# A vision-transformer layer on one core: rows of score maxima moved in two halves, the first embedding started before the constants, the second stage's first loads moved into the image loop

**Profiler page.** How to read it: one execution, slowest core, us unless ns; L and a number is a source line. 1 busy time by engine, 2 the same in 40 slices (tenths; PEclk the granted TensorE clock), 3 DMA queues, 4 the chain that set the end, 5 groups by cost and what they waited for, 6 DMA issues and landing times.

```text
span 3694.3 us, 86493 instructions
## 1 busy us (share of the span) xinstructions
PE 3538.2 (96%) x30479; PEld 2654.2 (72%) x30734; DVE 3062.1 (83%) x7295; ACT 2420.7 (66%) x5698; POOL 1808.5 (49%) x2960
## 2 busy tenths in 40 slices
PE   6999999999999999999999999996999999999998
PEld 5888888888888888888888888874555555555554
DVE  6888888888888888888888888875989989989987
ACT  3777777777777777777777777773554554554553
POOL 3666766667666776667766776663001101101000
PEclk9999999999999999999999999997999999999999
DMA  3444444444444444444444444433212222222211
GB/s 99 111 112 114 116 115 112 115 111 119 113 110 115 115 119 110 113 111 119 119 104 113 117 119 104 116 88 92 69 56 79 74 59 78 73 61 78 73 44 53
DMA packets 298315, 361.65 MB, mean 98 GB/s; under 512 B 28193, under 2 KB 264993, under 8 KB 297889
## 3 DMA queue, kind: packets, MB, share of 16 engines
q1 hardware_dynamic: 297888, 356.11, 36.7%
HBM read 131.80 MB, written 53.26 MB: 50 GB/s over the span
## 4 chain that ended last, share of the span: by engine, by line
PE 77%; DVE 9%; DMA 8%; issue 3%; SPq 1%; POOL 1%; ACT 1%; another core or an unknown queue 0%; DVEq 0%; POOLq 0%; ACTq 0%
PE ps L1357 12%; PE ps L1052 11%; PE ps L1100 7%; PE ps L1087 6%; PE ps L1366 6%; PE ps L1170 5%; PE ps L1124 5%; PE ps L1139 5%; PE ps L1189 4%; DMA mx_scratch<-mxT 4%; PE ps L1179 3%; DMA qZ<-mx_scratch 3%; PE ps L1381 2%; PE ps L1373 2%; PE ps L1147 2%
## 5 line engine op out<-in xcount | busy, mean ns | idle before, releaser
L1052 PE MATMUL ps<-xb,w_tok 128*128 128x196 f32 x3072 | 684.7, 347 | 0.3 <-DVE small L766 0.3
L862 DVE TENSOR_REDUCE mx<-ps 69x2 f32<-69x396 f32 x1024 | 520.8, 557 | 147.2 <-PE ps L1179 147.2
L1357 PE MATMUL ps<-X,cn_w 128*128 128x394 f32 x1536 | 584.5, 510 | 0.4 <-issue 0.4
L558 ACT ACTIVATE p<-ps 128x394 f32<-128x394 f32 x1024 | 454.5, 499 | 122.1 <-PE ps L1100 112.0
L1052 PEld LDWEIGHTS ps<-xb,w_tok 128*128 128x128 f32 x3072 | 490.3, 191 | 0.4 <-issue 0.4
L856 DVE TENSOR_REDUCE mx<-ps 128x4 f32<-128x512 f32 x512 | 339.0, 683 | 168.7 <-remote 168.0
L538 POOL TENSOR_SCALAR ve<-mv 128x4 f32<-128x4 f32 x64 | 19.8, 310 | 920.5 <-DVE mv L921 920.5
L1357 PEld LDWEIGHTS ps<-X,cn_w 128*128 128x128 f32 x1536 | 273.9, 190 | 250.5 <-issue 94.9
L1100 PE MATMUL ps<-qZ,kT 128*128 128x396 f32 (+1 forms) x2048 | 379.4, 319 | 48.2 <-DMA qZ<-mx_scratch 46.6
L509 POOL TENSOR_TENSOR h<-h,att 128x256 f32<-128x256 f32 (+1 forms) x256 | 187.3, 752 | 410.7 <-DVE att L851 410.7
L470 POOL TENSOR_SCALAR_AFFINE_SELECT p<-p 128x512 f32<-128x512 f32 x512 | 338.0, 660 | 78.0 <-ACT p L558 60.5
(11 more groups left out here) (140 smaller groups left out, 7932.2 us busy)
## 6 DMA issues: line engine op xcount, KB each, us to landing
qZ<-qT SPq DMA_DIRECT2D x256, 396.0 KB, 5.2
xb<-in_x SPq DMA_DIRECT2D x128, 588.0 KB, 7.2
kZ<-kT SPq DMA_DIRECT2D x512, 128.0 KB, 2.7
h_scratch<-h SPq DMA_DIRECT2D x128, 128.0 KB
hl<-h_scratch SPq DMA_DIRECT2D x64, 256.0 KB
hk<-h_scratch SPq DMA_DIRECT2D x64, 256.0 KB
out<-hk SPq DMA_DIRECT2D x64, 256.0 KB
h_scratch<-h SPq DMA_DIRECT2D x128, 69.0 KB
```

Source lines behind the costliest of these rows:

```text
L558: s.activation(p0[:, i, 2 * jj:2 * jj + 2, :], ps[:, (b0, b1)[jj], 0:2 * TE].rearrange("p (a b) -> p a b", b=TE)[:, :, 0:T], ACT.Exp).then ...
L862: v.tensor_reduce(mx[:T1, 1, 4 * i + c:4 * i + 4:2], ps[:T1, SBANK[3 * i + 1 + c], 0:2 * TE].rearrange("p (a b) -> p a b", b=TE), AX.X, AL ...
L1052: mm = t_.matmul(ps[:, W[ft], 0:NP], w_tok[:, k, ft * P:ft * P + P], xb[:, par, k, :], start=k == 0, stop=k == KT - 1)
L1357: mm = t_.matmul(ps[:, 2 * c + mt, 0:N2], cn_w1[:, f, mt * P:mt * P + P], X[:, c, state(cyc), f, :], start=f == 0, stop=f == FT - 1)
```

**Timings so far.**

- time, median of 3 executions (lowest to highest): 3697.5 us (3697.17 to 3704.69)
- profiled execution: its time; its span: 3697.29 us; 3694.3 us
- busy PE (TensorE matmul): 3538.2 us, 96% of the span
- busy DVE (VectorE), ACT (ScalarE), POOL (GpSimd): 83%, 66%, 49%
- mean granted TensorE clock: 0.991 of full speed
- chain of work that ended last: PE 77%, DVE 9%, DMA 8%, issue 3%
- DMA of one image `xb<-in_x`: size, issue to landing: 588.0 KB, 7.2 us

**Task.**

```python
h = patches(x) @ W.T + b                      # 768 -> 256, then cls_tok is put in front
h = h + attn(layernorm(h))                    # 16 heads of 16, causal
#   q = rms_norm(x W_DQ W_UQ); q = [q, q W_QR];  k likewise;  softmax(q k^T / 4, causal) v;  W_O
h = h + ffn(layernorm(h))
#   gf = sigmoid(MLP3(mean over rows));  3 cycles: tf = sigmoid(MLP4(out));
#   out = out + (0.1 + 2 range (0.7 gf + 0.3 tf - 0.5)) * twist(out)
```

**Change tried.**

- The maxima are transposed, copied and sent in two halves of 8 heads. Heads 0 to 7 of image m go out in the step that computes them: `mx_transpose(m, 0)` stands between the score matmuls of the third and fourth group of four heads and writes bank 7, and its copy stands between maximum reductions on VectorE. Heads 8 to 15 go one step later, where all 16 went before. Groups 0 and 1 of `scoresT` wait for the first half only, groups 2 and 3 for the second.
- The first embedding waits only for its own weights, the first image and two cleared banks; the products of the attention weights follow it. Large clears move from VectorE to GpSimd; the feed-forward weights are loaded after the second image.
- The loads of the first feed-forward quad (`hl`) are issued in step B-2 of the image loop; its statistics and normalization stand in steps B+1 and B+2. The loads of `hk` and of the second quad stay behind the loop, in that order.
- The small net `gnet` of the first quad moves behind the first layer-1 matmuls. At the end, the two last `bases` come before the two last `update`s.

```diff
+            sp.dma_start(w_tok[:], a["w_tok"]).then_inc(s_e, 16)
             load_x(0, 0)
+            sp.dma_start(tok_bT[:], a["tok_bT"]).then_inc(s_e, 16)
+            sp.dma_start(clsT[:], a["clsT"]).then_inc(s_e, 16)
+            for dst, src in small_w:
+                sp.dma_start(dst, src).then_inc(s_w, 16)
             load_x(1, 1)
-
-            sp.wait_ge(s_cv, 1)
+            for dst, src in later_w:
+                sp.dma_start(dst, src).then_inc(s_w2, 16)
+
+            sp.wait_ge(s_cv, 3)
             sp.wait_ge(s_pwc, 5)
             for n in range(8):
                 sp.dma_start(w_qkv[HD * n:HD * n + HD, :, n, :], small[:, :, :]).then_inc(s_blk, 16)
...
+            def max_rows(m, half):
+                use = m * 2 + half + 1
+                heads = slice(half * H // 2, half * H // 2 + H // 2)
+                sp.wait_ge(mxT_ready, use)
+                sp.dma_start(mx_dram[m % 2, heads, :], mxT[:, half, :].bitcast(F32)).then_inc(mx_stored, 16)
+                sp.wait_ge(mx_stored, use * 16)
                 sp.wait_ge(qZ_loaded, m * 32 + 32)
                 for c in range(2):
                     row = c * P // 2 + 3 * HD
-                    sp.dma_start(qZ[row:row + 1, c, :, 0:T].bitcast(F32),
-                                 mx_dram[m % 2:m % 2 + 1, c:H:2, :]).then_inc(mx_loaded, 16)
+                    sp.dma_start(qZ[row:row + 1, c, 4 * half:4 * half + 4, 0:T].bitcast(F32),
+                                 mx_dram[m % 2:m % 2 + 1, heads.start + c:heads.stop:2, :])\
+                      .then_inc(mx_loaded[half], 16)
...
             def step(n, r):
                 par = 1 - r % 2
                 if there(n - 2):
-                    max_rows(n - 2)
+                    max_rows(n - 2, 1)
...
                     load_x(n + 5, 1 - r % 2)
+                if there(n - 1):
+                    max_rows(n - 1, 0)
+                if n == B - 2:
+                    for p2 in range(2):
+                        sp.wait_ge(h1_stored[p2], 16 * 8 + 1)
+                    for c in range(4):
+                        load2(hl, 0, c, hl_loaded)
 
             images(sp, step)
...
-            for c in range(4):
-                load2(hl, 0, c, hl_loaded)
             for c in range(4):
                 load2(hk, 0, c, hk_loaded)
...
+            g.memset(qkv[:], 0.0).then_inc(s_cp, 1)
+            g.memset(k2[:].bitcast(F32), 0.0).then_inc(s_cp, 1)
+            g.memset(q2[:].bitcast(F32), 0.0).then_inc(s_cp, 1)
...
+            g.memset(qZ[:].bitcast(F32), 0.0).then_inc(s_cp, 1)
...
             def step(n, r):
...
                 if there(n - 1):
                     max_first(n - 1, 2, 7)
+                    mxT_copy(n - 1, 0)
                     max_halves(n - 1, 2, 8)
...
-            def mx_transpose(m):
+            def mx_transpose(m, half):
                 for t in range(2):
                     M = TS[t]
-                    mm = t_.transpose(ps[:H, MB, t * P:t * P + M], mx[:M, t, :], ident[:M, :M])
+                    mm = t_.transpose(ps[:H // 2, MB[half], t * P:t * P + M],
+                                      mx[:M, t, half * H // 2:half * H // 2 + H // 2], ident[:M, :M])
                 mm.then_inc(mx_transposed, 1)
...
-                if i == 0:
-                    pe.wait_ge(mx_loaded, m * 32 + 32)
+                if i % 2 == 0:
+                    pe.wait_ge(mx_loaded[i // 2], m * 32 + 32)
...
                 if there(m):
                     scores_mask(m, 2)
+                    if there(o):
+                        pe.wait_ge(ctx1_ready, n - 1)
+                    pe.wait_ge(s_max, n * 12 - 6)
+                    mx_transpose(m, 0)
                     scores_first(m, 3)
                     scores_halves(m, 1 - r % 2, 3)
                 if there(x):
...
                     pe.wait_ge(qkv_ready, x * 4 + 1)
+                    if there(m):
+                        pe.wait_ge(mxT_ready, m * 2 + 1)
                     project(x, 1)
...
+            pe.wait_ge(att_ready, 2 * B)
             for c in range(4):
                 x_transpose(0, c)
-            for c in range(4):
-                pe.wait_ge(x_ready[c], 2)
-            for l in range(3):
-                for G in range(2):
-                    gnet(0, G, l)
```

More of the change, by code:

```diff
@@ L176, in build @@
         u1 = sb("u1", [P, 2, N2])
+        hl = sb("hl", [P, 4, 2, 2, D])
+        hn2 = sb("hn2", [P, 4, 4, D])
+        st2 = sb("st2", [P, 4, 4, 6])
+        ve2 = sb("ve2", [P, 4, 4])
+        rstd2 = sb("rstd2", [P, 4, 4])
         SETS = ((0, 1, 2), (3, 4, 5))
@@ L185, in build @@
         PB = ((4, 6), (4, 7))
-        MB, CB = 0, (1, 2)
+        MB, CB = (7, 0), (1, 2)
         s_w = sem("weights_loaded")
+        s_e = sem("embedding_weights_loaded")
+        s_w2 = sem("later_weights_loaded")
+        s_kz = sem("padded_k_cleared")
+        s_ff = sem("feed_forward_constants")
         s_blk = sem("qkv_blocks_loaded")
@@ L268, in build @@
         QUADS = B // 8
+        GB0 = ((5, 6), (7, 4), (5, 6))
         def phases():
@@ L291, in build @@
             (wqr[:], a["wqr"]), (wkr[:], a["wkr"]), (woT[:], a["woT"]),
+        ]
+        later_w = [
             (cn_w1[:], a["cn_w1"].rearrange("(t p) m -> p t m", p=P)),
@@ L307, in build @@
         ]
-        N_CV = 21
+        N_CV = 11
+        N_CP = 16
         N_W = 16 * len(small_w)
+        N_W2 = 16 * len(later_w)
         def images(eng, step):
@@ L347, in _ @@
             sp.wait_ge(s_cv, N_CV)
+            sp.wait_ge(s_cp, N_CP)
+            sp.wait_ge(s_kz, 1)
             def pad(dst, src, pairs_, s):
@@ L360, in max_rows, with load2 @@
                     row = c * P // 2 + 3 * HD
-                    sp.dma_start(qZ[row:row + 1, c, :, 0:T].bitcast(F32),
-                                 mx_dram[m % 2:m % 2 + 1, c:H:2, :]).then_inc(mx_loaded, 16)
+                    sp.dma_start(qZ[row:row + 1, c, 4 * half:4 * half + 4, 0:T].bitcast(F32),
+                                 mx_dram[m % 2:m % 2 + 1, heads.start + c:heads.stop:2, :])\
+                      .then_inc(mx_loaded[half], 16)
+            def load2(dst, i, c, s):
+                for t in range(2):
+                    src = h1_dram[:, t * P:t * P + TS[t], :].rearrange("(g n) p d -> g p n d", n=2)
+                    sp.dma_start(dst[0:TS[t], c, t, :, :], src[i * 4 + c]).then_inc(s[c], 16)
             def step(n, r):
@@ L510, in residual, with norm2 @@
                      .then_inc(h1_ready, 1)
+            def norm2(i, c):
+                wait(mv2_ready[c // 2], i * 8 + 4 * (c % 2) + 4)
+                g.tensor_scalar(ve2[:, c, :], mv2[:, c, :, 1], LN_EPS, None, ALU.add).then_inc(ve2_done[c // 2], 1)
+                pool.wait_ge(ve2_done[c // 2], i * 2 + c % 2 + 1)
+                g.tensor_tensor(rstd2[:, c, :], ve2[:, c, :], power[:, 0:4], ALU.pow).then_inc(rstd2_done[c // 2], 1)
             def step(n, r):
@@ L514, in step @@
                     residual(n - 3, (r + 1) % 4)
+                if n == B + 1:
+                    norm2(0, 0)
+                    norm2(0, 1)
                 if there(n):
@@ L519, in step @@
                         select(n - 2, i)
+                if n == B + 1:
+                    norm2(0, 2)
+                    norm2(0, 3)
                 if there(n):
@@ L528, in step @@
                     norm(n + 2, 1)
+            g.memset(kZ[:].bitcast(F32), 0.0).then_inc(s_kz, 1)
             pool.wait_ge(s_cv, N_CV)
-            pool.wait_ge(s_w, N_W)
             images(pool, step)
[L535 to L542, removed]
+            for i in range(1, QUADS):
                 for c in range(4):
@@ L693, in _, with gnet0 @@
                 x_copy(0, c)
-            for l in range(3):
-                for G in range(2):
-                    gnet(0, G, l)
+            def gnet0(start, l):
+                if start:
+                    for G in range(2):
+                        gnet(0, G, l)
             for i, cyc, G, oi, ocyc in phases():
                 O = 1 - G
+                start = oi < 0
                 fresh = ocyc == CYCLES - 1 and oi + 1 < QUADS
@@ L705, in _ @@
                 gelu1(i, cyc, 2 * G)
+                gnet0(start, 0)
                 if oi >= 0:
@@ L711, in _ @@
                 gelu1(i, cyc, 2 * G + 1)
+                gnet0(start, 1)
                 if oi >= 0 and ocyc == 1 and oi + 1 < QUADS:
@@ L715, in _ @@
                 gelu2(i, cyc, 2 * G)
+                gnet0(start, 2)
                 if cyc == CYCLES - 1 and i + 1 < QUADS:
@@ L726, in _ @@
             v = nc.vector
[L727 to L734, removed]
@@ L735, in _ @@
-            dve.wait_ge(s_k2, 1)
-            v.memset(k2[:, :, :, 3, 0:1].bitcast(F32), 1.0).then_inc(s_cv, 1)
             for b in W:
                 v.memset(ps[:, b, :], 0.0).then_inc(s_cv, 1)
-            dve.wait_ge(s_cv, 2)
-            v.memset(qkv[:, :, :, V, :, HD:HD + 1].rearrange("p a t h o -> p (a t) h o"), 1.0).then_inc(s_cv, 1)
-            dve.wait_ge(s_w, N_W)
```

(119 more changed lines are left out.)

53 lines of the change are left out of this document (18 added, 35 removed).

**Outcome.** New time over old: 0.9866, so faster.

The changed kernel took 3650.09 us against 3699.04 us of before, a ratio of 0.9866 with a 95% interval of 0.9849 to 0.9883. The profiled spans are 3694.3 and 3649.9 us, 44.4 us apart.

The account below looks back on a forecast made before the run. The prediction took TensorE, busy almost without gaps, as the image loop's limit. Its terms, -43 + 19 - 6 - 14 + 9 = -35 us, gave 3662 us, range 3638 to 3686.

Parts of the forecast that it names:

- main cause: Image loop: half the rows of maxima leave some 3 us earlier, the rest are needed 2.4 us later, ending waits of about 1 us.
- the start: Kernel start: embedding begins about 13 us earlier, third image's matmuls perhaps 6 us earlier, its load still behind eight w_qkv issues; -6 us.
- the stage change: Loop to feed-forward: eight chunks instead of nine must land before the first update, moving it from 2584.57 to about 2570; -14 us.
- The 4 us held back for padded keys: Image loop: part of the 46.6 us wait left for late rows or padded keys, as SyncE issues three more DMAs a step.
- The term for that wait: Image loop: of TensorE's 46.6 us wait for the rows of maxima in 50 of 128 steps, 43 us would be regained.
- The price of the second pair of transposes: Image loop: the next TensorE instruction starts 0.15 us after the added pair, so 128 steps pay 19 us.
- The early load of the first feed-forward quad: Four chunks, 13 us of DMA, ahead of the second maxima and padded keys stall TensorE once; +9 us.
- The feared loss: Score stretch: transposes wait for VectorE and ScalarE, 0.5 us each step (64 us), about 3727 us; chance of slower 0.05.

**Why the prediction was right, and where its terms were off.**

The kernel became some 45 to 49 us faster, and by the profiles 44.4 us; forecast were 35 us, with the right main cause. The loop gave 9 us more than forecast; the differences of the other stretches (+4 us in the last steps, -1 at the start, -1 at the stage change, and -2 behind the first update, for which no term stood) cancel each other, and that is luck. Point by point:

- **Main cause: the rows of maxima no longer hold up TensorE.** The forecast was that sending half of the rows a step earlier, and needing the other half later, ends the usual wait. With this part of the change alone the kernel took 3657.44 us against 3695.36 us, 37.9 us faster. In the whole change the wait of TensorE on these rows fell from 46.6 us in 50 steps to 11.0 us in two, and 10.1 us of that are a new stall from another part of it. What made those steps wait is the landing of the store that the loads follow: 2.90 us on average in the 49 steps with a wait, 1.41 us in the 78 others. The halves took this off TensorE's path: with them alone late landings were fewer but not gone, 29 of 256 smaller stores, and TensorE waited for the rows once, 1.0 us. Loading the rows in two parts without sending any earlier left 42.5 us of the wait. The 4 us held back for padded keys that come late were about right: TensorE's listed wait for them rose from 2.6 to 6.3 us.
- **The term for that wait was too small.** 43 us were counted, the listed wait less a reserve. A listed wait of 0.78 us on average made its step 0.98 us longer than the steps without (19.88 against 18.90 us on average). The 0.2 us between them fit the overlap of matmuls: the list begins only at the listed end of the last one, and without a wait the next starts some 0.2 us before that (at 1516.62 us, where a pair of transposes ends at 1516.81). So the 54 steps with a wait (47 for the rows, 7 for the padded keys) cost 53 us. In the changed kernel 9 such steps are left, at 0.72 us each: 46 us gained.
- **The price of the second pair of transposes was too large.** 0.15 us a step, 19 us, was read from two starts. Steps without a wait went from 18.85 to 18.96 us, 0.11 us and 13 us in all; making the pair twice cost 12 to 17 us by the times and 0.07 us a step by its trace. Together the loop's 123 steps gained 33.2 us where 24 were forecast, and some 5 us more in the two other traces of the changed kernel. This is most of the miss of 10 us.
- **The early load of the first feed-forward quad was forecast at +9 us for one stall.** The stall came: 10.1 us of TensorE's waiting, for the second maxima behind eight issues and their transfers; the end of the loop cost 13.2 us. As with the rows, the listed wait is not the whole price: after it four matmuls of the scores took 1.65 us in place of 0.95, at a granted clock of 0.50.
- **The stage change was forecast at 14 us, held back by loads of the second quad, and gave 15.2 us.** VectorE waited 6.2 us for these loads and TensorE 7.7 us for the first update.
- **What the forecast did not see is that these two cancel.** It counted a net gain of 5 us for them. With the first quad loaded behind the loop again, the kernel took 3643.43 us against 3648.02 us beside it, and in earlier runs the same share of before as the changed kernel (0.9864 and 0.9866): the early load, as it was placed, gained nothing and cost up to some 5 us. By the traces it made the last steps 16.0 us longer and the way to the first update 13.6 us shorter. Loaded one chunk a step over four steps, the first quad is 10.1 us better than as placed; with the second quad loaded before `hk`, the kernel gained 12.6 us.
- **The start was forecast at 6 us, held back by the third image's load behind the weights' blocks, and gave 7.2 to 8.** The load was hardly the limit: TensorE waited 0.16 us for it. It came late to it itself, by a chain that was not counted: VectorE's small copies, 0.2 us each without GpSimd's clears, ended only at 18.8 us, when the clears did; the transposes of the first image followed at 20.69 us, and the second image's matmuls took 6.53 us at a mean granted clock of 0.63, after a stretch in which TensorE had been busy for 0.9 of 6.7 us. With the clears moved they took 4.15 us at full clock, and the load was the limit then, with a wait of 5.8 us. The 7.2 us are thus near the forecast in part by luck.
- **The feared loss, VectorE and ScalarE holding up the transposes inside the score stretch, did not come.** It would have shown as longer steps; they grew by 0.11 us, the price of the transposes, and TensorE's listed waits ahead of the transposes came to 1.7 us in the whole run.

**What to carry to other kernels.**

Price a wait by the length of the steps with and without it, not by the idle time that is listed, and a small added instruction in the same way. On a single in-order DMA queue, ask for each new issue what stands behind it: four small loads in place of two, ahead of the padded keys, cost 64 us, and eight early loads ahead of the maxima took back all that they were meant to gain. An early load belongs where the queue has just lost a regular one, and loads behind a stage belong in the order in which they are needed: with that, and the start set right, the kernel took 3619.07 us, 0.9793 of before.

**What the runs showed of the hardware that was not expected.**

- The store of the rows to HBM, 12 KB, was followed by its loads after 1.41 us in most steps of the kernel before, and after 2.3 to 3.5 us in 47 of the 128. Without the image loads the waits were the same (42.5 us in 47 steps), so these are not the cause. In every one of the 47 steps a 16 KB packet of the "instruction" queue began 0.2 to 1.3 us after the store's issue, and the loads were issued 1.0 to 1.2 us after that packet's end. Of the 81 other steps 71 had no such packet near the store; in ten it had ended by 0.12 us after the issue, or began only after 1.2 us. In the trace without image loads 45 of 45 late landings had their packet, in that with the rows loaded in two parts 55 of 55. So the trace puts the late landings down to these packets, by the queue's name the program's own instructions; no run took them away.
- Copies of 128x2 and casts of 128x128 elements on VectorE took 11.3 to 11.5 us while GpSimd cleared its tiles one after another, and 0.16 to 0.22 us once the clears were on VectorE and ScalarE. The Trainium skill, page "SBUF — State Buffer", section "Who interferes with whom", says that copies and casts can, where their operands allow it, take a pair of ports shared with GpSimd, and that whichever comes first blocks the other for a whole instruction. The trace agrees, and shows that the copies were held through a row of clears, not only one: they began at 7.30 us, and the clear running then ended at 10.55 us.
- After TensorE's wait of 10.1 us in the last steps, four matmuls of the scores took 1.65 us in place of 0.95. The granted clock was 1.00 from 2440 to 2450 us, 0.50 (1.2 GHz) from 2455 to 2470 us, two thirds of which were the wait, and 1.00 (2.4 GHz) again from 2475 us.
